# Setup and input blocks merged into one stage of a graph-network kernel

### What does this kernel compute?

```python
h = jnp.maximum(_layernorm(x, axis=-1), 0.0)                # x: 6250 x 256, float32
# inside the first layer, 64 scalar and 64 x 3 vector features of each node:
s0 = x0 @ W_sc0 * z * inv_m                                 # skip part
s1 = jnp.einsum('nuc,uv->nvc', x1, W_sc1) * z[:, :, None] * inv_m
h0 = x0 @ W_lin1_0 * z * inv_m                              # rows that the edges gather
h1 = jnp.einsum('nuc,uv->nvc', x1, W_lin1_1) * z[:, :, None] * inv_m
...                                                         # 106250 edges gather h, are weighted, summed by node
x = x + c_s * s + c_x * o
h = jnp.maximum(_layernorm(x, axis=-1), 0.0)
x = x + two_graph_attention_layers(h)
```

### What was edited?

Setup and input stage become one block, `front_stage`, unrolled over the 26 blocks. `x` is loaded once into one of eight slots with two neighbouring rows on a partition; the skip sum is made in that slot and stored from it. ScalarE makes ReLU without a permutation, and TensorE makes the permutation with the transpose: eight products of 64 columns of `h` with the identity. VectorE and TensorE signal the skip and the products tile by tile. The setup work is put between the blocks' work. The attention columns are made by TensorE products, the table for three thirds at once, and the clearing of `nodes` goes in 26 pieces and leaves out its last fifth.

```diff
-        setup_stage(nc, m)
-        input_stage(nc, m)
+        front_stage(nc, m)
...
             def transposes(n):
-                for c in range(2):
-                    for t in range(2):
-                        ins = nc.tensor.transpose(pT[u][:, c * PB + t * P:c * PB + (t + 1) * P],
-                                                  h[:, t, c * P:(c + 1) * P], m.ident[:])
+                for t in range(2):
+                    for part_of in range(4):
+                        at = (part_of // 2) * PB + t * P
+                        half = slice((part_of % 2) * MUL, (part_of % 2) * MUL + MUL)
+                        columns = h[:, t, 0:MUL] if part_of == 0 else h[:, t, MUL + part_of - 1:D:3]
+                        ins = nc.tensor.matmul(pT[n % 2][half, at:at + P], columns, m.ident[:], start=True, stop=True,
+                                               skip_group_check=True)
...
-            in_order(dve, (0, scales), (-1, statistics), (2, skip))
+            for n in range(NPB + 2):                      # VectorE
+                if n == 1:
+                    pair_scales()
+                    step_counts()
+                if 1 <= n <= NPB:
+                    scales(n - 1)
+                if n >= 2:
+                    skip(n - 2, 0)
+                    skip(n - 2, 1)
+                if n < NPB:
+                    statistics(n)
+                if n == 2:
+                    node_places()
+                elif n == 3:
+                    table()
+                elif n == 4:
+                    edge_flags()
+                elif n == 8:
+                    lane_places()
+                    second_weights()
+                elif n == 16:
+                    block_places()
...
-            in_order(act, (0, hidden), (-1, sd), (1, copy_hT), (2, rows))
+            for n in range(NPB + 2):                      # ScalarE
+                if 1 <= n <= NPB:
+                    hidden(n - 1)
+                    copy_hT(n - 1)
+                if n < NPB:
+                    deviation(n)
+                if n >= 2:
+                    rows(n - 2, 0)
+                    rows(n - 2, 1)
...
-            in_order(pe, (0, transposes), (1, products))
+            pair_scales()
+            for n in range(NPB + 1):                      # TensorE
+                if n < NPB:
+                    transposes(n)
+                if n >= 1:
+                    products(n - 1)
...
             def hidden(n):
                 for t in range(2):
-                    nc.scalar.activation(h[:, t, 0:MUL], x[:, t, 0:MUL], ACT.Relu,
-                                         bias=b.nm[u][:, t:t + 1], scale=b.rs[u][:, t:t + 1])
-                    ins = nc.scalar.activation(h[:, t, MUL:D].rearrange("p (c v) -> p v c", c=3),
-                                               x[:, t, MUL:D].rearrange("p (v c) -> p v c", c=3), ACT.Relu,
-                                               bias=b.nm[u][:, t:t + 1], scale=b.rs[u][:, t:t + 1])
+                    ins = nc.scalar.activation(h[:, t, :], x[:, t, :], ACT.Relu,
+                                               bias=b.nm[u][:, t:t + 1], scale=b.rs[u][:, t:t + 1])
```

More of the change, by code:

```diff
@@ L156, in load_last_quad, with pairs_of, rows_of, tile @@
     return eng.value_load(m.nsteps[0:1, 1:2], min_val=MIN_QUADS - 1, max_val=MAX_QUADS - 1)
-def setup_stage(nc, m):
+PAIRS = 2 * D
+X_SLOTS = 8
+ROW_SLOTS = 3
+def pairs_of(t, n):
+    return t[n * PB:(n + 1) * PB, :].rearrange("(p t) d -> p (t d)", t=2)
+def rows_of(t, n):
+    return t[bass.ds(n * PB, PB), :].rearrange("(t p) d -> p t d", p=P)
+def tile(a, w=D):
+    return a[:, 0:2 * w].rearrange("p (t d) -> p t d", t=2)
+def chunks(a, c=2):
+    return a.rearrange("p (c n) -> p c n", c=c)
+def front_stage(nc, m):
     io = m.io
+    V = nc.vector
     with ExitStack() as ctx:
-        def sb(name, shape, dt=F32):
-            return ctx.enter_context(nc.sbuf_tensor(name, shape, dt))
         def sem(name):
-            return m.sems.enter_context(nc.semaphore(name))
-        free = [0]
+            return m.sems.enter_context(nc.semaphore("fr_" + name))
+        def ps(name):
+            return ctx.enter_context(nc.psum_tensor("fr_" + name, [P, 512], F32))
+        areas = [[m.nodes, 4 * NC, 5 * NC], [m.scratch, 0, SCRATCH]]
         def part(parts, width, dt=F32):
-            a = m.scratch[0:parts, free[0]:free[0] + width]
-            free[0] += width
-            assert free[0] <= SCRATCH
+            area = next(a for a in areas if a[1] + width <= a[2])
+            a = area[0][0:parts, area[1]:area[1] + width]
+            area[1] += width
             return a if dt == F32 else a.bitcast(dt)
+        b = Mem()
+        b.x = [part(P, PAIRS) for _ in range(X_SLOTS)]
+        b.h = [part(P, PAIRS) for _ in range(2)]
+        b.hT = [part(P, 2 * PB) for _ in range(2)]
+        b.rows = [part(P, PAIRS) for _ in range(ROW_SLOTS)]
+        b.stat = [part(P, 12) for _ in range(2)]
+        b.mv = [part(P, 4) for _ in range(2)]
+        b.sd = [part(P, 2) for _ in range(2)]
+        b.rs = [part(P, 2) for _ in range(2)]
+        b.nm = [part(P, 2) for _ in range(2)]
         ends = part(1, 2 * NG, I32)
@@ L181, in setup_stage @@
         spans = part(1, NB * NG)
[L182 to L189, removed]
+        widest, wide, wins, ones_row, incl = [part(1, NG) for _ in range(5)]
+        span, span7, span5 = [part(1, NG, I32) for _ in range(3)]
         rows3 = part(1, 3 * NG)
@@ L194, in setup_stage @@
         gcols = part(VP, NG)
-        hit = part(VP, QV * NG)
-        step = part(VP, QV * 7)
-        step_i = part(VP, QV * 3, I32)
+        wide_area = part(P, 3 * QV * NG)
+        hit, hit2 = wide_area[0:VP, 0:QV * NG], wide_area[0:VP, QV * NG:3 * QV * NG]
+        wT = wide_area[:, 0:2 * D]
+        step = part(VP, 7 * QV)
+        step_i = part(VP, 3 * QV, I32)
         iota_i = part(P, 3, I32)
@@ L208, in setup_stage @@
         done_by = part(1, QT + 1)
[L209 to L227, removed]
+        att_col = part(P, 8)
+        head_of = part(P, 2 * HEADS)
+        att_sel = part(P, 8 * HEADS)
+        ps_rows, ps_first = ps("rows"), ps("first")
+        pT = [ps(f"pT{u}") for u in range(2)]
+        pO = [[ps(f"pO{u}{t}") for t in range(2)] for u in range(2)]
+        x_in = [sem(f"x_in{r}") for r in range(X_SLOTS)]
+        st_skip = [sem(f"st_skip{r}") for r in range(X_SLOTS)]
+        st_rows = [sem(f"st_rows{r}") for r in range(ROW_SLOTS)]
+        (s_bn, s_mv, s_sd, s_rs, s_nm, s_h, s_pT, s_hT, s_pO, s_rows, s_skip) = [
+            sem(n) for n in ("bn", "mv", "sd", "rs", "nm", "h", "pT", "hT", "pO", "rows", "skip")]
+        (s_ends, s_edges, s_dstrows, s_lin1, s_nvec, s_w, s_zero, s_blank, s_ident, s_iota, s_lanes, s_heads, s_sel, s_dve, s_pairs,
+         s_first, s_bc, s_tab, s_tabback, s_flags, s_attT, s_att_wT, s_att, s_att_out) = [
+            sem(n) for n in ("ends", "edges", "dstrows", "lin1", "nvec", "weights", "zeroed", "blank", "ident", "iota", "lanes",
+                             "heads", "sel", "dve", "pairs", "first", "rows_broadcast", "table_stored", "table_loaded",
+                             "flags_stored", "attT", "att_wT", "att", "att_out")]
+        WEIGHTS = 2 + 2 + 3 + 6 + 6
+        marks = {}
         block = ctx.enter_context(nc.Block())
@@ L231, in _, with load, weight, first_layer @@
         def _(sp):
+            def load(n):
+                r = n % X_SLOTS
+                if n >= X_SLOTS:
+                    sp.wait_ge(st_skip[r], 16 * (n // X_SLOTS))
+                sp.dma_start(b.x[r], pairs_of(io["x"], n)).then_inc(x_in[r], 16)
+            def weight(dst, src):
+                sp.dma_start(dst, src).then_inc(s_w, 16)
+            def first_layer():
+                sp.wait_ge(s_zero, 1)
+                for c in range(2):
+                    for half in range(2):
+                        rows = slice(half * MUL, half * MUL + MUL)
+                        at = half * MUL
+                        scalar_part = c == 0 and half == 0
+                        sp.dma_start(m.lin1[rows, c, at:at + MUL],
+                                     io["W_lin1_0" if scalar_part else "W_lin1_1"]).then_inc(s_lin1, 16)
+                        sp.dma_start(m.lin1[rows, c, 2 * MUL + at:2 * MUL + at + MUL],
+                                     io["W_sc0" if scalar_part else "W_sc1"]).then_inc(s_lin1, 16)
@@ new lines, in line_rows, with table_out @@
+            def line_rows():
+                rows_at = [io["dst_line"][k * GE:(NG + k) * GE].rearrange("(g j) -> g j", j=GE) for k in range(2)]
+                sp.dma_start(line[:, 0:GE], rows_at[0]).then_inc(s_dstrows, 16)
+                sp.dma_start(line[:, GE:GE + 2], rows_at[1][:, 0:2]).then_inc(s_dstrows, 16)
+            def table_out():
+                sp.wait_ge(s_dve, TABLE_DONE)
+                for k in range(3):
+                    sp.dma_start(m.steps_i[k, :].rearrange("(v q) -> v q", q=QV),
```

(292 more changed lines are left out.)

389 lines of the change are left out of this document (151 added, 238 removed).

### What does the profiler show before the change?

How to read it: one execution, slowest core, us unless ns; L and a number is a source line. 1 busy time by engine, 2 the same in 40 slices (tenths; PEclk the granted TensorE clock), 3 DMA queues, 4 the chain that set the end, 5 groups by cost and what they waited for, 6 DMA issues and landing times. The chain is left out here.

```text
span 3569.6 us, 105041 instructions
## 1 busy us (share of the span) xinstructions
PE 2938.7 (82%) x33900; PEld 2191.9 (61%) x33901; DVE 2374.5 (67%) x7260; ACT 1316.7 (37%) x4738; POOL 2543.1 (71%) x2519
## 2 busy tenths in 40 slices
PE   3688888888888759898989898975888888888886
PEld 2455555555555547676767676754666666666665
DVE  6587777787877736666666666654666666666665
ACT  4633333333333224444444444432333333333332
POOL 3277777777777647777777777746777777777773
PEclk9899998898988955555555555555555555555555
DMA  6744444444444434444444444433444444444442
GB/s 199 221 129 130 127 130 131 127 131 127 127 130 127 119 90 124 124 129 124 123 124 126 123 124 130 124 86 110 123 121 122 120 123 121 128 125 122 122 121 82
DMA packets 259185, 450.20 MB, mean 126 GB/s; under 512 B 83953, under 2 KB 162357, under 8 KB 259007
## 3 DMA queue, kind: packets, MB, share of 16 engines
q0 software_dynamic: 119808, 334.13, 33.7%
q1 hardware_dynamic: 139327, 115.47, 10.6%
HBM read 389.29 MB, written 60.10 MB: 126 GB/s over the span
## 5 line engine op out<-in xcount | busy, mean ns | idle before, releaser
L1465 POOL DMA_INDIRECT nodes<-z_rows,scratch x1664 | 1675.8, 1007 | 611.5 <-issue 482.9
L961 POOL DMA_INDIRECT scratch<-h_rows,scratch x832 | 835.6, 1004 | 328.4 <-issue 307.7
L1542 PE MATMUL ge_part<-nodes,scratch 128*32 128x64 f32 x13312 | 445.3, 311 | 29.8 <-DVE scratch L1725 26.8
L1437 ACT COPY scratch<-ge_part 128x260 f32<-128x260 f32 x208 | 78.3, 376 | 963.2 <-PE ge_part L1547 963.2
L1542 PEld LDWEIGHTS ge_part<-nodes,scratch 128*32 128x32 f32 x13312 | 346.6, 166 | 67.7 <-DVE scratch L1725 41.9
L1099 DVE TENSOR_TENSOR nodes<-ce_w,scratch 128x768 f32<-128x768 f32 x416 | 376.9, 948 | 0.0
L1005 PE MATMUL ce_part<-nodes,scratch 128*32 128x128 f32 (+1 forms) x6656 | 314.3, 337 | 74.4 <-DVE nodes L1099 73.9
L1432 ACT ACTIVATE scratch<-scratch 128x32 f32<-128x32 f32 x1664 | 375.3, 309 | 0.1
L985 PE MATMUL ce_w<-fc_sb,scratch 64*128 64x256 f32 x1664 | 272.9, 452 | 97.4 <-ACT scratch L892 97.4
L1725 DVE TENSOR_TENSOR scratch<-scratch 128x256 f32<-128x256 f32 x624 | 242.2, 415 | 144.7 <-ACT ge_fac L1423 101.3
L1005 PEld LDWEIGHTS ce_part<-nodes,scratch 128*32 128x32 f32 x6656 | 201.8, 121 | 183.5 <-DVE nodes L1099 92.1
(11 more groups left out here) (217 smaller groups left out, 5510.8 us busy)
## 6 DMA issues: line engine op xcount, KB each, us to landing
nodes<-z_rows,scratch POOLq DMA_INDIRECT x1664
nodes<-hT SPq DMA_DIRECT2D x56, 256.0 KB
scratch<-x SPq DMA_DIRECT2D x52, 256.0 KB, 3.8
scratch<-h_rows,scratch POOLq DMA_INDIRECT x832
z_rows<-scratch SPq DMA_DIRECT2D x28, 264.0 KB
z_rows<-nodes SPq DMA_DIRECT2D x28, 264.0 KB
nodes<-x_skip SPq DMA_DIRECT2D x28, 256.0 KB, 3.0
x_rows<-nodes SPq DMA_DIRECT2D x28, 256.0 KB
```

The lines of the kernel that those rows point to most:

```text
L961: nc.gpsimd.indirect_dma_start(xg[u][:, i * D:(i + 1) * D], None, m.h_rows, bass.IndirectOffsetOnAxis(ap=idx[r][:, k:k + 1], axis=0)).then ...
L1465: nc.gpsimd.indirect_dma_start(zg[r][:, k * ZW:(k + 1) * ZW], None, m.z_rows[layer], bass.IndirectOffsetOnAxis(ap=idx[r][:, k:k + 1], axis ...
L1542: ins = nc.tensor.matmul(ps_part[j * TW:(j + 1) * TW, h * HF:(h + 1) * HF], weighted(k, h), zg[r][:, k * ZW + h * HF:k * ZW + (h + 1) * HF ...
```

### What were the times without the change?

| | before |
|---|---|
| time, median of 3 runs | 3572.5 us (3571.79 to 4697.56) |
| the profiled execution's own time | 3571.49 us |
| span of its trace | 3569.6 us |
| PE / DVE / ACT / POOL busy | 2938.7 / 2374.5 / 1316.7 / 2543.1 us |
| DMA | 450.20 MB, mean 126 GB/s |
| VectorE's skip of one tile, L634 and L636 | 279 and 408 ns |
| moments, L542 and L546 | 416 and 165 ns each |
| ReLU, L655 (64 columns) and L657 (192, permuted) | 422 and 712 ns |
| copy of the transposes, L665; square root, L553 | 575 and 261 ns |

### What happened to the run time?

The edit cost 3.4% of the run time.

| | before | after |
|---|---|---|
| time, median | 3570.76 us (8 runs) | 3693.48 us (8 runs) |
| ratio, 95% interval | | 1.0344 [1.0332, 1.0356] |
| span of the profiled execution | 3569.6 us | 3685.9 us |
| first VectorE instruction of the convolution | 145.40 us | 261.55 us |
| spacing of the blocks (first to last reciprocal, over 25) | 3.32 us | 9.12 us |

The change costs 3.4%. The span grew by 116.3 us and the convolution starts 116.15 us later, so what was lost was lost ahead of it; behind it both kernels take 3424 us. One of the 8 runs of before took 4697.56 us, from a cause that isn't known; the others lie between 3568 and 3573 us.

What follows compares the result with a forecast made beforehand. A serial round through all engines was taken to bound each block: 188 us for 26 blocks, plus start 12, setup about 12, attention columns 3, end 5, so the convolution starts near 220 us, 75 later: 3648 us, range 3615 to 3712.

Steps and rivals of the forecast that it cites:

- The identity products: Eight TensorE products per block ahead of the convolution, estimated at about 1.3 us from 256-column products, less if halves overlap.
- the clock in the sum: TensorE's steps in each block's round: identity products about 1.3 us and products 1.99 us, with 2.4 GHz as the main case.
- slow case: TensorE, idle for half of each round, may be granted 1.2 instead of 2.4 GHz: about 3.3 us more per block, up to 3733 us.
- The start: Beginning of the stage ahead of the convolution, with load and step counts: adds 12 us.
- the ring: Serial round through all engines for each input block, ahead of the convolution: 7.25 us, 188 us for 26 blocks.
- the setup work in it: VectorE setup standing between statistics and scales, about 12 us, and the attention columns, 3 us.
- The case without a binding ring: Blocks ahead of the convolution run at TensorE's 4 us each; the front ends near 120 us, the kernel takes 3546 us.

### Why was the prediction right, and where its sum was short?

The prediction said slower, 3648 us with a range up to 3712; measured were 3693.48 us, 123 us above before where 77 were forecast. Direction and mechanism held, the size was short by some 45 us.

**The main cause is the order of work in the queues of VectorE and ScalarE, and it was named.** In the changed kernel VectorE takes the skip of block n-2 (the sum that needs the products) ahead of the statistics of block n (the moments of its rows). The skip needs products that TensorE does only behind the identity products of block n-1, those need its ReLU, and that needs the scales VectorE has just made. So each block goes round all engines before the next one can start: the spacing of the blocks rose from 3.32 to 9.12 us. With the old order put back on both engines (skip one block later and behind the statistics, ScalarE's copy and scaling of rows one block later too) and everything else of the change kept, the kernel took 3569.11 us, no different from before. With the new order alone in the old kernel it took 3728.08 us in its one run, 156 more. Both directions show it. VectorE's swap by itself, statistics ahead of the skip without the extra block of lag, took 3647.22 us, 46 less than the change; what ScalarE's order does alone wasn't run.

**The identity products.** The prediction gave them 1.3 us, as an estimate from products twice as wide and from an overlap of the two halves. At the full clock they take 1.13 us, so the estimate was near. In the changed kernel they take 1.98 us, at the half clock. They are no cause: with transposes and the permuting ReLU back, the time was 3689.25 us.

**The step that failed is the clock in the sum.** The prediction reckoned TensorE's two steps at the full clock, 1.3 and 1.99 us, and kept the half clock for a slow case in one sentence. The trace shows that case over most of the stage: the windows of the blocks have a granted clock of 0.64 to 0.83, which is a mix of 1.2 and 2.4 GHz. TensorE sat idle for about 4 us in each ring ahead of the identity products, and these then ran at 0.50 (for example from 177.8 to 179.7 us), the products behind them partly so: 1.98 us instead of 1.13, and 3.2 us instead of 2.0, per block 2.1 us. With added products that fill TensorE's gap, the last seven blocks, at a granted clock of 1.00, stand 6.74 us apart, against 8.87 us for the same blocks without them: again 2.1 us, or some 54 us over 26 blocks (an estimate). The time of that run fell by 31 us, from 3693.48 to 3662.77 us; its early blocks were still at the lower clock, and it met a stall of 7.65 us that the changed kernel hadn't. The slow case of the prediction had 3.3 us per block, more than was measured. The Trainium skill, TensorE: Matmul & The Clock Gate, section "What's actually happening", says that "the default state is throttled, and activity releases the throttle"; the trace agrees, since the added work alone took the granted clock of the last blocks from about 0.7 to 1.00.

**The start.** The prediction had 12 us for the load and the step counts; the first scales came at 18.9 us. A VectorE instruction on 104 elements, which took 0.20 us before, took 7.70 us while GpSimd cleared memory from 8.63 to 17.58 us, and ended 0.06 us after the clears did. No run tested this by itself, but the same pair stands in four of the five traces with the merged stage, each time with an end within 0.1 us of the last clear. The Trainium skill, GPSIMD Engine Reference, section "Key points", says that GpSimd shares its SBUF interfaces with VectorE and contends with some of its modes; the row fits that. Where the instruction took 0.36 us beside the same clears, in the execution with the transposes back, the first scales came at 13.0 us.

**The sum, mended.** 25 spacings of 9.12 us make 228.1, the start 18.9 and the end 14.6: 261.6 us, against 220 forecast. If the last round is counted as a block too, 26 blocks took 237 us where 203 had been forecast (188 for the ring, 15 for the setup work in it), and the start makes the other 7. The 34 us of the blocks are a difference of errors. The clock makes about 55. Against that the ring at the full clock is 6.74 us and not 7.25, which takes off 13, and the mean spacing, with the setup work in it, is only 0.25 us above that of the last blocks, some 6 us over the stage and not 15, which takes off 9. So it was in part luck that the time came out within the range: two generous terms hid some 22 us of what the clock cost. In one block of the trace (177.78 to 186.63 us) TensorE's two steps took 5.10 us where 3.29 were forecast, and all the rest 3.75 where 3.95 were.

**What the change was to bring.** One load of x less and the setup overlapped are worth little here. With the old order in place the stage ends 11 us earlier (134.5 against 145.4 us), and of that the timed runs show nothing that stands clear of their interval. The case without a binding ring had been put at 3546 us, with 4 us a block and the front ending near 120 us. With the old order back the spacing was 4.10 us on average, as reckoned, but the first scales came only at 19.3 us and the end took 12.8. DMA wasn't the only limit that was near: in the kernel before ScalarE was busy for 18.07 of the 20 us in which DMA was at 1.00, and with the old order in the merged stage TensorE was for all 20.00.

### What carries over to other kernels?

Before merging stages, write down for each engine the order of its queue with block numbers, and follow one item back: if it waits for something that needs an instruction just ahead of it in the same round, the round is serial, however low the busy shares are. The lag between producing and consuming a block is worth more than the work inside: here one block of lag and one swap, on VectorE and ScalarE together, were worth 124 us, while eight matrix products against four transposes were worth nothing that could be told apart.

A serial ring can be longer than the sum of its steps at full speed: here TensorE, idle for about 4 us of each round, ran at the lower clock, and a round took 8.87 us in place of 6.74. Price it with TensorE at the clock that a row with similar gaps shows. And compare spacings over blocks in the same state: a mean over the whole stage mixed setup work, stalls and both clocks.

### What did the runs show of the hardware?

- With idle gaps of about 4 us per round TensorE had a granted clock of 0.64 to 0.83 (1.2 GHz for much of the stage), and added products with unused results made the kernel 31 us faster. The clock in before, with gaps of about 1 us in rounds of 3 to 4 us, was recorded at 0.99 from 44 to 144 us.
- Products with 64 columns of weights into the two halves of the output overlap: 16 instructions of 128 columns took 1.13 us at the full clock, where 8 instructions of 256 columns, as many columns in all, took 1.99 us.
- A VectorE instruction of 0.20 us took 7.70 us beside a chain of memory clears on GpSimd, each about 0.95 us long, and the same with the old order, with the statistics first and with the added products (7.70, 7.70 and 7.69 us), but 0.36 us in the one with the transposes back, where the clears ran too. Later in the stage a second one (128x128, 0.23 us with the old order) took 0.58 us in the changed kernel, 2.24 with the transposes back, 5.38 with the statistics first and 7.65 with the added products; the last three ended within 0.1 us of the end of GpSimd's second chain of clears. So in these rows a held-up instruction waited for the whole rest of the chain and not for one clear. Which instruction meets it is a matter of timing, and a few microseconds of a short stage, or of a comparison, can hang on it.
